# Attention of a four-layer tower: softmax and output projection in one unrolled stage, with the row sums inverted per unit

## What was changed

Both stages become one, `stage_attend`, with all 16 units written out instead of a loop. Per unit SyncE stores the four rows of sums to DRAM (two units later) and loads each back over its head's 32 partitions into `RB` (three units later). VectorE inverts the whole `RB`, 128x512, in the middle of its maxima, and GpSimd multiplies the unit's part of `AO` by it in place. The selection matrix, its matmuls and the separate product go away. After the last unit TensorE projects the four batches straight out of `AO` into the banks `at`, and ScalarE copies the result to `Y`.

```diff
-            with eng.Fori(0, B - 1) as b:
+            for b in range(B):
                 for hg in range(NG):
                     turn(b, hg)
-            for hg in range(NG):
-                turn(B - 1, hg)
...
# SyncE, after the unit's maxima
+                def share(k):
+                    if 0 <= k - 2 < U:
+                        u = k - 2
+                        sp.wait_ge(ao_ready, u + 2)
+                        if u >= 2:
+                            sp.wait_ge(share_spread[u % 2], 16 * AG * (u // 2))
+                        sp.dma_start(share_d[u % 2], AO[AD:P:Q4, u % NG, u // NG * T:(u // NG + 1) * T]) \
+                            .then_inc(share_stored[u % 2], 16)
+                    if 0 <= k - 3 < U:
+                        u = k - 3
+                        sp.wait_ge(share_stored[u % 2], 16 * (u // 2 + 1))
+                        if u >= 2:
+                            sp.wait_ge(ao_scaled, u - 1)
+                        for h in range(AG):
+                            sp.dma_start(RB[u % 2][h * Q4:(h + 1) * Q4, :],
+                                         share_d[u % 2, h:h + 1, :].to_broadcast([Q4, T])) \
+                                .then_inc(share_spread[u % 2], 16)
...
# GpSimd, scale(NG * b + hg - 4) at the end of a unit
+                    pool.wait_ge(inverted, u + 1)
+                    part = AO[:, u % NG, ds(u // NG * T, T)]
+                    pool.tensor_tensor(part, part, RB[u % 2][:], ALU.mult).then_inc(ao_scaled, 1)
...
# TensorE, after the last unit
+                for b in range(B):
+                    pe.wait_ge(ao_scaled, NG * (b + 1))
+                    for f in range(2):
+                        n = 2 * b + f
+                        if n >= 2:
+                            pe.wait_ge(y_copied, n - 1)
+                        for j in range(2):
+                            for g in range(NG):
+                                t0 = b * T + (2 * f + j) * P
+                                mm = pe.matmul(at[f][:, j * D:(j + 1) * D], AO[:, g, t0:t0 + P], wo[:, g, :],
+                                               start=(g == 0), stop=(g == NG - 1))
+                        mm.then_inc(y_mm, 1)
...
# ScalarE, after the last unit
+                    act.activation(Y[:, 2 * n:2 * n + 2, :], at[n % 2][:].rearrange("p (j d) -> p j d", d=D), ACT.Copy) \
+                        .then_inc(y_copied, 1)
...
# VectorE
                     for i in range(NA):
+                        if i == NA // 2:
+                            invert(NG * b + hg - 3)
                         if i == NA - TAIL // 2:
                             copy_out(b, hg)
                         if ahead:
                             maxima(*ahead, i)
+
+                def invert(u):
+                    if u < 0:
+                        return
+                    dve.wait_ge(share_spread[u % 2], 16 * AG * (u // 2 + 1))
+                    dve.reciprocal(RB[u % 2][:], RB[u % 2][:]).then_inc(inverted, 1)
...
+                for u in range(U - 3, U):
+                    invert(u)
...
-def stage_heads_out(nc, AO, Y, wo, out_bias):
...
-        stage_heads_out(nc, AO, Y, w["o"], out_bias)
+            stage_attend(nc, V, AO, Y, w["o"], out_bias, split_d, share_d, ident_d, causal)
```

More of the change, by code:

```diff
@@ L957, in _, with stage_attend @@
                             .then_inc(v_copied, 1)
-def stage_softmax(nc, V, AO, split_d, ident_d, causal):
+def stage_attend(nc, V, AO, Y, wo, out_bias, split_d, share_d, ident_d, causal):
     if causal:
@@ L1000, in stage_softmax @@
         mt = s.ps("mt", [P, TB, P], BF16)
+        RB = [s.sb(f"RB{i}", [P, T]) for i in range(2)]
+        U = B * NG
         loaded = s.sem("loaded")
+        inverted = s.sem("inverted")
+        share_stored = [s.sem(f"share_stored{i}") for i in range(2)]
+        share_spread = [s.sem(f"share_spread{i}") for i in range(2)]
+        ao_scaled = s.sem("ao_scaled")
+        y_mm = s.sem("y_mm")
+        y_copied = s.sem("y_copied")
+        bo_loaded = s.sem("bo_loaded")
         identb_ready = s.sem("identb_ready")
@@ L1060, in turn @@
                     maxima(b, hg)
+                    share(NG * b + hg)
+                def share(k):
[15 more added lines that the diff above has]
+                                .then_inc(share_spread[u % 2], 16)
                 sp.dma_start(ident[:], ident_d).then_inc(loaded, 16)
@@ L1064, in _ @@
                 load(0, 1)
+                if out_bias is not None:
+                    sp.dma_start(wo[AD + 1:AD + 2, 0, :], out_bias.unsqueeze(0)).then_inc(bo_loaded, 16)
                 units(sp, turn)
+                for k in range(U, U + 3):
+                    share(k)
             @block.gpsimd
@@ L1118, in turn, with scale @@
                         split(*after(b, hg, 1))
+                    scale(NG * b + hg - 4)
+                def scale(u):
+                    if u < 0:
[3 more added lines that the diff above has]
+                    pool.tensor_tensor(part, part, RB[u % 2][:], ALU.mult).then_inc(ao_scaled, 1)
                 pool.sem_inc(max_split, 2)
@@ L1123, in _ @@
                 units(pool, turn)
+                for u in range(U - 4, U):
+                    scale(u)
             @block.tensor
@@ L1226, in _ @@
                 units(pe, turn)
+                pe.wait_ge(a_max, NA * U)
+                if out_bias is not None:
+                    pe.wait_ge(bo_loaded, 16)
+                for b in range(B):
[10 more added lines that the diff above has]
+                        mm.then_inc(y_mm, 1)
             @block.scalar
@@ L1255, in _ @@
                 units(act, turn)
+                for n in range(2 * B):
+                    act.wait_ge(y_mm, n + 1)
+                    act.activation(Y[:, 2 * n:2 * n + 2, :], at[n % 2][:].rearrange("p (j d) -> p j d", d=D), ACT.Copy) \
+                        .then_inc(y_copied, 1)
             @block.vector
@@ L1389, in stage_attention @@
-def stage_attention(nc, X, Y, ident_d, split_d, w, bias_cols, v_bias, causal, rope=None, out_bias=None):
+                for u in range(U - 3, U):
+                    invert(u)
+def stage_attention(nc, X, Y, ident_d, split_d, share_d, w, bias_cols, v_bias, causal, rope=None, out_bias=None):
     with ExitStack() as stack:
@@ L1397, in stage_attention @@
             stage_heads(nc, X, V, split_d, w, bias_cols, v_bias, rope)
-            stage_softmax(nc, V, AO, split_d, ident_d, causal)
-        stage_heads_out(nc, AO, Y, w["o"], out_bias)
+            stage_attend(nc, V, AO, Y, w["o"], out_bias, split_d, share_d, ident_d, causal)
 def stage_router(nc, XT, COMB, ident_d, gate_d, E, top, weight, HOT=None):
@@ L2580, in tower @@
     queries = nc.dram_tensor("queries", (P, TL, D), F32, kind="Internal").ap()
+    share_d = nc.dram_tensor("share", (2, AG, T), F32, kind="Internal").ap()
     sorted_x = nc.dram_tensor("sorted_x", ((NT + 8) * P, D), F32, kind="Internal").ap()
@@ L2614, in tower @@
             stage_load(nc, "a0_loaded", pairs)
-            stage_attention(nc, XT, Y, ident, split_d, w, a["no_bias"], a["no_v_bias"], True, a["rope"])
+            stage_attention(nc, XT, Y, ident, split_d, share_d, w, a["no_bias"], a["no_v_bias"], True, a["rope"])
         stage_rows(nc, H, Y, XT, ident, post="add", second="rms", w=a["g2"])
@@ L2627, in tower @@
             stage_spectral(nc, w, a["w_qkv"], a["u_qkv"], a["sp_qkv"], a["w_proj"], a["u_proj"], a["sp_proj"])
-            stage_attention(nc, XT, Y, ident, split_d, w, a["no_bias"], a["no_v_bias"], True)
+            stage_attention(nc, XT, Y, ident, split_d, share_d, w, a["no_bias"], a["no_v_bias"], True)
         stage_rows(nc, H, Y, XT, ident, post="ln")
@@ L2642, in tower @@
             stage_binary(nc, w)
-            stage_attention(nc, XT, Y, ident, split_d, w, a["a2_bias"], a["a2_bv"], False, out_bias=a["a2_bo"])
+            stage_attention(nc, XT, Y, ident, split_d, share_d, w, a["a2_bias"], a["a2_bv"], False, out_bias=a["a2_bo"])
         stage_rows(nc, H, Y, XT, ident, post="ln", second="ln", w=a["c_ln1_w"], b=a["c_ln1_b"])
@@ L2650, in tower @@
             stage_load(nc, "a3_loaded", pairs)
-            stage_attention(nc, XC, Y, ident, split_d, w, a["no_bias"], a["no_v_bias"], True, a["rope"])
+            stage_attention(nc, XC, Y, ident, split_d, share_d, w, a["no_bias"], a["no_v_bias"], True, a["rope"])
         with ExitStack() as st:
```

## The program it belongs to

```python
scores = jnp.einsum('bhqd,bhkd->bhqk', q, k) / jnp.sqrt(jnp.float32(HEAD_DIM))
scores = jnp.where(causal, scores, -jnp.inf)
attn = jax.nn.softmax(scores, axis=-1)
out = jnp.einsum('bhqk,bhkd->bhqd', attn, v)
return out.transpose(0, 2, 1, 3).reshape(B, S, D) @ wo
```

## The kernel as it stood

| | |
|---|---|
| median of 3 runs | 4747.4 us (4746.4 to 4748.04) |
| the profiled execution | 4746.11 us, span 4744.4 us |
| TensorE busy | 3626.4 us (76%) |
| VectorE busy | 2393.0 us (50%) |
| ScalarE busy | 1302.8 us (27%) |
| GpSimd busy | 1170.3 us (25%) |
| maxima L1263, VectorE, x784 | 488.3 us |
| copies into `AO` L1275, VectorE, x64 | 44.1 us |
| product with the inverses L1377, VectorE, x32 | 39.1 us |
| projection L1363, TensorE, x512 | 113.1 us |

### One profiled run, no edit

How to read it: one execution, slowest core, us unless ns; L and a number is a source line. 1 busy time by engine, 2 the same in 40 slices (tenths; PEclk the granted TensorE clock), 3 DMA queues, 4 the chain that set the end, 5 groups by cost and what they waited for, 6 DMA issues and landing times. The chain is left out here.

```text
span 4744.4 us, 58770 instructions
## 1 busy us (share of the span) xinstructions
PE 3626.4 (76%) x15458; PEld 2176.6 (46%) x15459; DVE 2393.0 (50%) x6866; ACT 1302.8 (27%) x2567; POOL 1170.3 (25%) x2162
## 2 busy tenths in 40 slices
PE   7788888887579689995795694798479569388757
PEld 5355555555334445553344362224234346256434
DVE  0599999995466211113462223574566311387232
ACT  2333333332135211111452112363235112111211
POOL 0388888884011000000210101100011010166000
PEclk9788888888789799996897796799689789699878
DMA  2333333331122010000320501220121030100000
GB/s 89 98 72 72 72 72 72 72 72 27 35 85 64 4 40 20 20 0 26 98 64 4 177 31 44 84 57 14 45 84 55 22 123 21 36 0 1 19 20 18
DMA packets 116691, 240.58 MB, mean 51 GB/s; under 512 B 18195, under 2 KB 83093, under 8 KB 111893
## 3 DMA queue, kind: packets, MB, share of 16 engines
q1 hardware_dynamic: 95556, 200.71, 15.8%
q10 hardware_dynamic: 17874, 29.40, 1.7%
q0 software_dynamic: 3072, 8.39, 0.5%
HBM read 194.41 MB, written 42.21 MB: 50 GB/s over the span
## 5 line engine op out<-in xcount | busy, mean ns | idle before, releaser
L1263 DVE TENSOR_REDUCE sm_MX<-sm_at 128x1 f32<-128x512 f32 (+3 forms) x784 | 488.3, 655 | 229.6 <-PE sm_at L1142 160.6
L582 PEld LDWEIGHTS cell_so<-cell_SQ,cell_ident 128*128 128x128 f32 x2048 | 428.7, 221 | 135.8 <-issue 111.0
L582 PE MATMUL cell_so<-cell_SQ,cell_ident 128*128 128x128 f32 x2048 | 479.9, 396 | 5.3 <-POOL cell_SQ L694 5.3
L594 PE MATMUL cell_kb<-KN,cell_sel 128*128 128x512 f32 x512 | 345.3, 763 | 181.5 <-DVE cell_T L625 177.1
L672 ACT ACTIVATE cell_S<-cell_T 128x128 f32<-128x128 f32 x1024 | 284.3, 278 | 643.2 <-DVE cell_T L632 639.6
L703 POOL TENSOR_TENSOR cell_BS<-cell_S,BT 128x128 f32<-128x128 f32 x1024 | 415.7, 406 | 179.5 <-ACT cell_S L672 118.8
L1245 ACT ACTIVATE sm_EX<-sm_bt 128x1024 f32<-128x1024 f32 (+2 forms) x416 | 372.0, 922 | 270.0 <-PE sm_bt L1161 196.4
L1591 PE MATMUL ex_first<-XT,ex_w 128*128 x896 | 407.4, 599 | 24.8 <-DMA ex_w<-in_e_w 14.2
L1138 PE MATMUL sm_at<-sm_KS,sm_QS 96*128 96x512 bf16 (+3 forms) x1024 | 305.1, 349 | 127.4 <-DMA sm_KS<-split_k 99.5
L890 POOL TENSOR_TENSOR hd_parts<-hd_R,hd_parts 128x512 bf16<-128x512 f32 x64 | 74.1, 1158 | 1092.3 <-ACT hd_parts L916 1092.3
L632 DVE TENSOR_TENSOR cell_T<-cell_BS,cell_T 128x128 f32<-128x128 f32 x1024 | 297.6, 291 | 21.9 <-POOL cell_BS L703 4.2
(11 more groups left out here) (346 smaller groups left out, 5403.7 us busy)
## 6 DMA issues: line engine op xcount, KB each, us to landing
cell_QB<-queries SPq DMA_DIRECT2D x64, 512.0 KB, 7.7
Y<-queries SPq DMA_DIRECT2D x64, 512.0 KB, 8.5
sp_w<-in_e_w ACTq DMA_DIRECT2D x28, 1024.0 KB, 8.6
split_q<-hd_parts SPq DMA_DIRECT2D x96, 128.0 KB
split_k<-hd_parts SPq DMA_DIRECT2D x96, 128.0 KB
sm_QS<-split_q SPq DMA_DIRECT2D x64, 192.0 KB
sm_KS<-split_k SPq DMA_DIRECT2D x64, 192.0 KB
ex_w<-in_e_w SPq DMA_DIRECT2D x12, 768.0 KB, 6.7
```

Source lines behind the costliest of these rows:

```text
L582: mm = pe.matmul(so3, ident[:], SQ[(i - 1) % 2][:, :, :, j], start=(j == 0), stop=(j == HD - 1))
L594: pe.matmul(kb[g % 4][:], sel[i % 2][:], KN[:, 2 * pp:2 * pp + 2, :], start=True, stop=True).then_inc(kb_ready, 1)
L1263: dve.tensor_reduce(MX[hg % 2][:, qt, heads[0]:heads[-1] + 1], at[(NA * hg + i) % 2][:, 0:len(heads) * n] .rearrange("p (h k) -> p h k", k=n),
```

## Expected

TensorE was taken to set the pace, busy 47.83 us of 50 in steady causal units. Stalls costing about 124 us against 125 gained, plus a few for seams and clock, gave 4752 us, range 4700 to 4785.

## On the chip

Change in run time: +0.58%.

The changed kernel takes 4775.94 us (median of 4 runs, 4770.52 to 4778.18) against 4747.65 us (4 runs): ratio 1.0058, 95% interval 1.0041 to 1.0076. It is 28 us, or 0.6%, slower. The profiled execution took 4775.0 us, with a span of 4773.0 us.

What follows compares the result with a forecast made beforehand.

Steps and rivals of the forecast that it cites:

- The stall would not be hidden: Causal units: the reciprocal before reduction 5 stalls TensorE about 3.0 us in each of 11 units, 33 us a stage.
- The clock after a stall: Whole kernel: the clock after stalls, not sized alone, within a few us added for seams and clock.
- The stall without mask: Stage without a mask: TensorE has a little slack, so 2.3 us a unit, 25 us for the stage.
- The end of a block: Last copy of attention output to last copy of Y: 60.1 us becomes 28.9, gaining 31 a stage, 125 for four.
- The written-out loop and the DMA issues on SyncE: Attention stages: unrolling the loop and issuing the DMAs on SyncE were counted as costing nothing.
- VectorE's slack takes in half: VectorE's slack, 15 us in 50, absorbs half of each reciprocal: cost about 62 us, time 4684 us; chance of faster 0.36.

## Afterwards

### Why the prediction was right on the mechanism and short on the size

**The main cause.** VectorE's reciprocal of 128x512, 3.34 us in one piece in the middle of a unit, keeps TensorE from the next score bank for 2.50 us, and the idle time takes the granted clock from 1.00 to 0.50 for several microseconds. The reciprocals cost 161.6 us: with them cut from 512 columns to 16 and all else in place the kernel took 4614.35 us (one execution), against 4775.94. That is more than the 125 us that the joined end of the four blocks brings and the 16 us that the written-out loop brings.

**The stall would not be hidden (forecast: 3.0 us of TensorE in each of 11 causal units, 33 us a stage).** Right in kind. Two score banks, reductions in order and a full TensorE make nearly every stalled microsecond count. The stall itself was 2.50 us. The end of reduction 5 came 3.7 us after that of reduction 4, where the forecast had 4.1: the reciprocal took 3.34 us, not 3.4 to 3.5, and its record and that of the next reduction each begin some 0.08 us before the one ahead of them ends. With the stall filled by matmuls, and so at the full clock, the unit took 12.95 us against 10.31, 2.6 us more; over 33 units that is 87 us, where 99 had been forecast.

**The clock after a stall (forecast: part of "a few" us for the whole kernel).** This is the term that was mis-sized: it cost about 56 us, an estimate from the two readings that follow. A stretch of 3.5 us with TensorE busy for 1.22 is followed by one at a granted clock of 0.50, the lower of the two levels. Filling 33 causal stalls with 11 matmuls each kept the clock at 1.00 and took the kernel from 4775.94 to 4732.51 us: 43.4 us, 1.3 per stall. The other 13 us are those of the stage without mask, below. Each stall is thus paid twice, as the wait and as slower work behind it, where a 512-column matmul takes 0.61 us instead of 0.39. The trace of before had no clock below 1.00 in the causal stretch that was read, and nothing there could give the price. The Trainium skill, "TensorE: Matmul & The Clock Gate", Part 1, says that the gate sets the array's clock by how busy the array has been recently; the trace agrees, with a fall behind 42 of 44 stalls and none in the steady causal units whose stalls were filled.

**The stall without mask (forecast: 2.3 us a unit, 25 for the stage).** Right for the stall, and short by the clock again. TensorE waits there 1.88 us for VectorE. The first such unit, whose clock did not fall, took 15.80 us against 13.68, 2.1 more; the steady ones with a fall took 17.07, another 1.3 us. Over 11 stalls and 10 falls that gives an estimate of 23 and 13 us; with the short reciprocals the stage was 36.4 us shorter. The split rests on this one unit, since no kernel filled the stalls of this stage. In all the reciprocals were put at 124 us and cost 162.

**The end of a block (forecast: 31 us each, 125 in all).** Right: from the last copy into `AO` to the last copy of `Y`, 60.8 us became 28.4 in the first block, and 125 us were won over four. The two trips of the sums, the last reciprocal and the product were done at 1607.04, 14.3 us after the projection began at 1592.73, within its first three batches. One trip had been put at 7 us; both together took less than 9, from the end of the last copy at 1593.56 to the reciprocal at 1602.34.

**The written-out loop and the DMA issues on SyncE (forecast: nothing).** Wrong for the loop, in the other direction. With only the loop written out the kernel took 4732.9 against 4748.46 us. The loop had a table load of 1.28 us in front of each batch's first exponential, 12 in all against 4; eight loads, at 1.28 us each, are 10.3 us of the 15.6. The rest was not traced to a cause. The trace of before showed it: units of 11.6 us among those of 10.31. The Trainium skill, "Runtime: NRT & Kernel Launch", Instruction fetch mechanics, says that an engine's sequencer streams a long kernel's instructions in by itself, at a cost that is mostly hidden; the trace agrees, with 10.30 us for a written-out unit and 10.31 for one in the loop. For the DMAs it was right in this kernel: TensorE never waited for the keys in its steady units. With the reciprocals cut to 16 columns it did, 10.5 us in 16 waits.

**VectorE's slack takes in half (the forecast's way to a faster kernel).** It did not, as placed, but it can: VectorE had waits of 0.58 and 1.43 us before single reductions. With the reciprocal in four parts of 128 columns, in front of the reductions that used to wait, the unit was 11.09 us, the clock 1.00 and the kernel 4637.34 us, 2.3% below before. VectorE was then busy 46.34 us of 50. So it is not the sum of VectorE's work that cost the time here, but how long one instruction of it held up a full TensorE.

**The balance.** The forecast had 124 us paid, 125 won and a few for seams and clock, about +5 us. In the traces the units of the four stages took 160.9 us more: 163.5 for the reciprocals, 8.6 less for the loop, and 5.9 that the kernel with short reciprocals still lost against the one with only the loop written out. The ends took 125 us less, and the rest of the program 7 less, for a reason not known. That gives the +28.6 of the spans. That the time lies inside the range of 4700 to 4785 us is partly luck: without the 15.6 us of the loop, which the forecast did not have, it would have been about 4791.5.

### What to carry to other kernels

An instruction put on an engine with slack is free only in pieces that fit the single waits of that engine; ask how long each wait is, not how large their sum. Where the stalled engine is TensorE, add to the stall what the lower clock behind it costs, here half as much again. Before joining or writing out loops, look at the units of a loop one by one: the odd ones show what the loop itself costs.

### What was not expected of the hardware

A wait of TensorE of only 2.50 us in a unit of 14 us was enough to halve the granted clock behind it, in 32 of 33 causal units; without the mask 1.88 us in a unit of 17 us did it in 10 of 11. Such a fall cost 1.3 us. Four reciprocals of 128 columns took 0.94 us each, 3.76 together, against 3.34 for one of 512 and 0.24 for one of 16, so a cut costs about 0.14 us, by an estimate from these rows. And a hardware loop around the exponentials brought a 1.28 us table load into each pass.
